# Toeplitz loads cut into four bands of 32 partitions, and a later kernel sum, in a four-layer S4D block with an MoE behind it

**Profile.** How to read it: one execution, slowest core, us unless ns; L and a number is a source line. 1 busy time by engine, 2 the same in 40 slices (tenths; PEclk the granted TensorE clock), 3 DMA queues, 4 the chain that set the end, 5 groups by cost and what they waited for, 6 DMA issues and landing times.

```text
span 1241.9 us, 25635 instructions
## 1 busy us (share of the span) xinstructions
PE 712.1 (57%) x8323; PEld 602.5 (49%) x8324; DVE 846.1 (68%) x1909; ACT 527.6 (42%) x1033; POOL 612.3 (49%) x786
## 2 busy tenths in 40 slices
PE   0005803779476885779386950355786888886000
PEld 0004703767376655767286740355675667665000
DVE  8997682738764594749674689987764767666372
ACT  1426971007810394018610683222453555556263
POOL 4172300415633274316542483487777771167783
PEclk9999955969798897979797985555898999999555
DMA  8600069996089904994199210011343443343132
GB/s 301 252 0 1 0 190 336 376 386 247 5 309 386 386 11 159 387 386 163 47 345 331 102 68 0 37 38 57 119 139 119 143 136 103 101 131 109 49 101 85
DMA packets 119536, 206.17 MB, mean 166 GB/s; under 512 B 18060, under 2 KB 41880, under 8 KB 118936
## 3 DMA queue, kind: packets, MB, share of 16 engines
q1 hardware_dynamic: 111256, 188.13, 42.7%
q0 software_dynamic: 8192, 16.79, 4.7%
HBM read 167.92 MB, written 36.96 MB: 165 GB/s over the span
## 4 chain that ended last, share of the span: by engine, by line
issue 30%; POOL 27%; PE 18%; DVE 16%; ACT 6%; POOLq 1%; DMA 1%; SPq 0%; ACTq 0%; DVEq 0%
PE bank L979 9%; POOL zbuf L506 7%; POOL var L526 5%; PE bank L997 4%; POOL toep L577 4%; PE bank L924 2%; POOL mean_of L515 1%; ACT toep L670 1%; ACT hres L676 1%; POOL rstd_of L482 1%; DVE stats L1035 1%; PE bank L955 1%; POOL m L520 1%; POOL zbuf L577 1%; POOL var L524 1%
## 5 line engine op out<-in xcount | busy, mean ns | idle before, releaser
L863 PE MATMUL bank<-zbuf,toep 128*128 128x128 f16 (+3 forms) x4096 | 195.9, 213 | 132.3 <-DVE zbuf L1179 80.0
L863 PEld LDWEIGHTS bank<-zbuf,toep 128*128 128x128 f16 x4096 | 189.9, 106 | 139.6 <-issue 73.9
L506 POOL TENSOR_TENSOR zbuf<-zbuf,w_cur 128x256 f32<-128x256 f32 x120 | 89.7, 747 | 212.4 <-DVE zbuf L1231 212.4
L1231 DVE TENSOR_REDUCE zbuf<-bank 128x256 f32<-128x512 f32 x128 | 88.1, 689 | 117.9 <-PE bank L863 117.7
L563 POOL DMA_INDIRECT z_sorted<-toep x128 | 135.4, 1058 | 49.9 <-issue 35.3
L979 PE MATMUL bank<-toep 128*128 128x256 f16 x1056 | 132.0, 276 | 27.0 <-issue 17.4
L726 ACT ACTIVATE glu_work<-bank,unscale_cur 128x512 f32<-128x512 f32 x64 | 42.5, 664 | 234.0 <-PE bank L883 234.0
L896 PE MATMUL bank<-wo_cur,glu_work 128*128 128x256 f32 x512 | 134.8, 409 | 3.2 <-ACT glu_work L726 2.7
L979 PEld LDWEIGHTS bank<-toep 128*128 x1056 | 95.4, 98 | 54.1 <-issue 41.7
L896 PEld LDWEIGHTS bank<-wo_cur,glu_work 128*128 128x128 f32 x512 | 96.5, 199 | 44.1 <-issue 17.0
L482 POOL TENSOR_TENSOR rstd_of<-var,neg_half 128x16 f32<-128x16 f32 (+1 forms) x20 | 52.8, 2641 | 124.6 <-DVE var L1048 124.4
(11 more groups left out here) (238 smaller groups left out, 1563.8 us busy)
## 6 DMA issues: line engine op xcount, KB each, us to landing
toep<-kernels_dram SPq DMA_DIRECT2D x128, 1024.0 KB, 14.0
toep<-z_sorted SPq DMA_DIRECT2D x88, 128.0 KB
y_sorted<-toep SPq DMA_DIRECT2D x88, 128.0 KB
z_sorted<-ln_tmp SPq DMA_DIRECT2D x2, 3072.0 KB, 24.8
z_sorted<-ln_tmp SPq DMA_DIRECT2D x1, 5120.0 KB, 27.2
hres<-in_x SPq DMA_DIRECT2D x1, 4096.0 KB, 12.4
toep<-in_x SPq DMA_DIRECT2D x1, 4096.0 KB, 13.4
out<-hres SPq DMA_DIRECT2D x8, 512.0 KB, 2.6
```

The source lines that it names most:

```text
L506: G.tensor_tensor(y, y, w, ALU.mult).then_inc(s_yw, 1)
L863: last = MM(dst[:, d * (B // 4):, :], toep16[:, g % SLOTS, c, d * P:(d + 1) * P, k], z_conv[:, 0:QUADS - d * (B // 4), g * GROUP + c].rear ...
L1231: V.tensor_reduce(y_conv[:, :, g].rearrange("p q c t -> p c q t"), bank[g % 4][:, :].rearrange("p (c q t k) -> p c q t k", c=GROUP, t=4, k=2),
```

**Timings so far.**

| | before |
|---|---|
| time, median of 3 runs (range) | 1250.44 us (1250.2 to 1251.49) |
| time of the profiled execution / its span | 1243.76 us / 1241.9 us |
| TensorE matmul busy | 712.1 us (57%) |
| VectorE busy | 846.1 us (68%) |
| ScalarE busy | 527.6 us (42%) |
| GpSimd busy | 612.3 us (49%) |
| Toeplitz loads | 128 of 1024 KB, median 14.0 us from issue to landing |
| convolution matmuls | 4096, 195.9 us busy, mean 213 ns |
| moved by DMA in all | 206.17 MB, mean 166 GB/s |

**Computes.**

```python
# NL = 4 layers, H = 128 channels, Lz = 512
z = _layernorm_channels(h, ln_w[i], ln_b[i])
...
K = 2.0 * jnp.einsum('hn,hnl->hl', C, jnp.exp(dtA[:, :, None] * l)).real
kf = jnp.fft.rfft(K, n=2 * Lz)
uf = jnp.fft.rfft(z, n=2 * Lz)
y = jnp.fft.irfft(uf * kf, n=2 * Lz)[..., :Lz]       # causal convolution, one filter per channel
y = y + z * D_skip[:, None]
y = jax.nn.gelu(y)
out = jnp.einsum('oh,bhl->bol', W, y) + bvec[None, :, None]
z = out[:, :Hh] * jax.nn.sigmoid(out[:, Hh:])
h = z + h
```

**Change tried.** The Toeplitz load of a group becomes four transfers of 32 partitions each. The band that starts at partition `row` leaves out its first 96 - `row` columns (96, 64, 32 and 0 of 512), which hold zeros in all of its partitions. In the first layer the first use of each slot loads the full width, since the slots held other data; later loads leave the zeros that lie there. To tell the two apart, the first and the last layer are taken out of the loop of the queue that issues the loads. TensorE waits for four times the count on the slot's semaphore. `kernel_sum` moves on VectorE from behind group 1 to behind group 5, its transposes on TensorE from behind group 1 to behind group 9, and the lag of the bias adds grows from 6 to 11 groups, which also puts `bias_rows` behind group 22, from 12.

```diff
+SUM_GROUP, TURN_GROUP, BIAS_LAG = 5, 9, 11
...
+        toep_lines = toep16.rearrange("p s g l k -> p s g (l k)")
...
-            with sp.Fori(0, NL) as layer:
+            ROWS = P // 4
+
+            def load_kernels(layer, keep_zeros):
                 for g in range(GROUPS):
                     s = g % SLOTS
                     if g == SLOTS:
...
                     sp.wait_ge(s_conv, layer * GROUPS + (GROUPS + last_user + 1))
                     first = KPAD - (P - 1)
-                    src = bass.AP(kd, layer * (H * KROW * 2) + (g * GROUP * KROW + first) * 2,
-                                  [[2, P], [KROW * 2, GROUP], [1, 2 * L]])
-                    sp.dma_start(toep16[:, s].rearrange("p g l k -> p g (l k)"), src).then_inc(s_toep[s], 16)
+                    for row in range(0, P, ROWS):
+
+                        skip = P - ROWS - row if keep_zeros or g >= SLOTS else 0
+                        src = bass.AP(kd, layer * (H * KROW * 2) + (g * GROUP * KROW + first + row + skip) * 2,
+                                      [[2, ROWS], [KROW * 2, GROUP], [1, 2 * (L - skip)]])
+                        sp.dma_start(toep_lines[row:row + ROWS, s, :, 2 * skip:2 * L], src).then_inc(s_toep[s], 16)
+
+            load_kernels(0, False)
+            with sp.Fori(1, NL - 1) as layer:
+                load_kernels(layer, True)
+            load_kernels(NL - 1, True)
...
-                    pe.wait_ge(s_toep[g % SLOTS], (layer * users + g // SLOTS + 1) * 16)
+                    pe.wait_ge(s_toep[g % SLOTS], (layer * users + g // SLOTS + 1) * (4 * 16))
...
-                    if g == 1:
+                    if g == TURN_GROUP:
...
-                LAG, biased = 6, 0
+                LAG, biased = BIAS_LAG, 0
                 for g in range(GROUPS):
                     reduce(g)
-                    if g == 1:
+                    if g == SUM_GROUP:
                         kernel_sum()
```

**After the run.** The edit cost 10.3% of the run time.

The kernel with the change takes 1377.74 us (median of 10 runs, 1371.18 to 1382.9) against 1248.93 us of the kernel before (10 runs): a ratio of 1.1033, 95% interval 1.1005 to 1.1061, or 129 us slower. The profiled execution took 1377.98 us with a span of 1376.1 us, 134 us above the span before.

What follows compares the result with a forecast made beforehand. The prediction took the second half of each convolution stage to be bound by Toeplitz loads at 386 GB/s. Fewer bytes -20, hole filled by the later kernel sum -12, more transfers +6: -26 us, 1224 us; range 1206 to 1310 us.

Steps and rivals of the forecast that it cites:

- likeliest case: Bands in the convolution stages load at 386 GB/s like whole loads; 26 us less, 1224 us; chance of faster 0.58.
- The second half of each convolution stage is bound by its loads: Second half of each convolution stage: DMA busy throughout at 386 GB/s, TensorE working only 18.46 of 28 us.
- The bands move at 386 GB/s, so their 9.4% fewer bytes save 20 us: Convolution stages: 20 loads a layer, each with 9.4% fewer bytes, save 5.1 us a layer, 20 us over four.
- The other 12 loads of a layer land during the projection and are off the path, except in the first layer: Of each layer's Toeplitz loads, 12 land during the projection and cost no time, except in the first layer.
- The later kernel sum fills a hole, 12 us: Early in each convolution stage, moving the sum closes DMA idle time: 3 x 2.7 + 4 = 12 us saved.
- Four times as many transfers cost 6 us: Toeplitz loads: issue and completion of four times as many transfers take 6 us off the gain.
- The rival, that writes of 32 partitions meet in half of the memory's entrances: Toeplitz loads: 32-partition transfers run slower than 128-partition ones; kernel ends at about 1440 or near 1285 us; chance 0.37.
- Half the rate: Rival's stronger case: a banded group takes 4.9 us, 44 us more a layer, first layer's full loads 33 us; about 1440 us.
- an overlap at 300 GB/s: Rival's milder case: bands overlap in part, a group takes 3.2 us, 9 us more a layer; kernel near 1285 us.

**Why the prediction was wrong.**

The prediction was 26 us less, 1224 us, from a likeliest case in which the bands move as fast as the whole loads did; its range was 1206 to 1310 us. Measured were 1377.74 us.

**Main cause.** A transfer that writes 32 neighbouring partitions moves at 224 GB/s in this stream, one over all 128 partitions at 386 GB/s, and the convolution stages wait for these loads. The same 512 transfers of 256 KB took 1415.92 us (one run, on another chip) with each on 32 partitions and 1241.71 us with each on 128. And in one burst ahead of the first layer, six transfers of 512 KB ran at about 210 GB/s to partitions 0 to 63, six at 387 GB/s to 32 to 95, six at about 210 GB/s to 64 to 127. So which partitions a transfer writes decides, and neither the size, nor the count, nor how many partitions there are. That is as if partitions 0 to 63 and 64 to 127 had one half of the write bandwidth each. The traces show rates and not the ports behind them. The Trainium skill ("SBUF — State Buffer", The DMA port swizzle) states that split, by bit 6 of the partition number; the rates of the burst bear it out. The split by itself does not give 224 GB/s: with loads to both halves queued at all times, the two could have been written side by side, and for the most part were not. Why is open; what the packet records show of it stands in the last section.

**The sum with the measured rate.** A layer has 32 groups, of which 20 are loaded inside the convolution stage. A banded group of 0.950 MB takes 4.24 us instead of 2.72 us; 80 groups on the path make +122 us. The 12 full-width groups ahead of the first layer take 4.68 us each, another +24 us. The later kernel sum gives back 14 us. Together +132 us; measured were +129 us. By the trace, the second layer's convolution stage grew from 69.4 to 97.4 us, 28 us. By the rate that is 20 x 1.52 = 30.4 us, less the 3.8 us that the later sum alone took off this stage (69.4 to 65.6 us): 26.6 us.

Point by point:

- *The second half of each convolution stage is bound by its loads.* Right, which is why a slower rate went straight into the time: TensorE's wait for loads ahead of the convolution matmuls grew from 31.2 to 129.9 us over the four layers.
- *The bands move at 386 GB/s, so their 9.4% fewer bytes save 20 us.* This is the step that failed. The likeliest case carried the rate of a 128-partition transfer over to one of 32 partitions, of which the trace before had no stream at all; they moved at 224 GB/s, and in place of -20 us stood +122 us, and +24 us for the full-width bands ahead of the first layer. The saving of bytes itself is real: at 224 GB/s a packet of 1664 bytes took 125.9 ns and one of 2048 bytes 155.8 ns, and bands with all columns took 1415.92 us (one run, on another chip) against 1377.74 us. What it would bring at 386 GB/s was not run.
- *The other 12 loads of a layer land during the projection and are off the path, except in the first layer.* Right even at the lower rate: they still land during the projection, by about 532 and 696 us in the second and third layers, ahead of the next convolutions at 556 and 719 us. In the first layer they are part of the stage's growth from 85.4 to 132.9 us.
- *The later kernel sum fills a hole, 12 us.* Right: without the bands it gave 14 us (1233.84 against 1247.99 us), and TensorE's 3.45 us wait for the sum was gone from the second to the fourth layer.
- *Four times as many transfers cost 6 us.* Right in size, though no row stood behind the 6 us: with 128 partitions each they cost 1241.71 - 1233.84 = 7.9 us for 384 more, about 20 ns each.
- *The rival, that writes of 32 partitions meet in half of the memory's entrances.* It named the mechanism that the rates fit, at a chance of 0.37 and with two wrong prices. Half the rate gave about 1440 us (its terms, with the hole's 12 us taken off, add up to 1447), an overlap at 300 GB/s 1285 us; measured was 0.58 of the rate, 224 GB/s, hardly more than a half, and 1377.74 us lies between them, above the range's 1310 us. The range left out the prediction's own case of half the rate. The overlap between bands, which it leaned on, hardly came, though a band took 14.5 to 15.8 us from issue to landing and so others were queued at any time.

**What to carry to other kernels.**

A rate read from 128-partition transfers need not hold for others. Before cutting a load by partitions to save bytes, count which halves (0 to 63, 64 to 127) each piece writes: here a cut into bands had to save 1 - 224/386 = 42% of the bytes to break even, and it saved 9.4%. A piece over partitions 32 to 95 was fast only among its like. The same load cut along the free dimension, with every piece over 128 partitions, cost 20 ns a piece. In a stage bound by a stream of loads, look for what delays the issue of the next load: TensorE stood 3.5 us for the kernel sum ahead of group 2 and so freed its slots late; with the sum asked for behind group 9 this wait was gone from three of four layers, and the kernel gained 14 us.

**What the runs showed of the hardware that was not expected.**

- A stream of transfers to 64 partitions ran at the full 387 GB/s when it started at partition 32, and at about 210 GB/s (205 to 218 in windows of 2 us) when it started at 0 or 64.
- Transfers to partitions 0 to 31, 32 to 95 and 96 to 127, in flight together, averaged only 210 to 235 GB/s. In the second layer, from 440 to 500 us, this cut of a group moved 210 GB/s, and the one into 0 to 63 and 64 to 127 moved 224. Why the fast kind gains nothing among the slow ones is open.
- Queued transfers to partitions 0 to 63 and to 64 to 127 hardly overlapped: 223 to 225 GB/s with four bands of 32 and with two of 64, although every second pair of bands, or every second transfer, writes the other half.
- Transfers of one kind stood even lower, at about 210 GB/s, than the alternating ones at 224. The packet records suggest that the difference is what overlap there is. With groups cut into 0 to 63 and 64 to 127, the mean packet, taken in steps of 0.5 us from 440 us of the span, falls every 2.3 us, the time of one 512 KB transfer, from some 163 ns to some 140 ns; with transfers of one kind it stood near 167 ns. That looks like an overlap only where a transfer to one half gives way to one to the other. It was not tested by a run.
